# Loads, first event, fold banks and last product rearranged in a conditioned attention and feed-forward kernel

## The edit

The condition numbers and the mixing weights were one array, loaded by ScalarE's queue. Now the numbers alone (27 columns) are the first transfer in SyncE's queue, ahead of the token rows, and the weights (`w_cond`) come by ScalarE's queue. The keys and values of head group 0 come in one transfer, and one event scales tokens, keys and values, where values had an event of their own; TensorE computes this event after all four `mix` tiles instead of after three. VectorE finds the scale of the first queries before it takes the low part of the first keys. Eight filler matmuls instead of five stand before the first keys. In the fold, RANK goes to `pD[0]` and SUM to `pD[1]`, the large products alternate in `pP`. At the end the last dense product comes as the fourth in a row, and the last two quarters of the product with the folded matrix run output part by output part, each closed by its low-rank matmul.

```diff
-    WARM, WARM_LONG, WARM_KEYS = 5, 4, 5
+    WARM, WARM_LONG, WARM_KEYS = 5, 4, 8
...
-        EVENTS = {"first": (("x", "k"), NT + 1), "v0": (("v",), 2), "q0": (("q",), 3), "kv1": (("kv",), 2), "q1": (("q",), 3), "d0": (("d",), 3)}
+        EVENTS = {"first": (("x", "kv"), NT + 1), "q0": (("q",), 3), "kv1": (("kv",), 2), "q1": (("q",), 3), "d0": (("d",), 3)}
...
+        def fold_bank(c):
+
+            return {RANK: pD[0], SUM: pD[1]}[c] if c in (RANK, SUM) else pP[(number("fold", 0) + c) % 2]
...
+            sp.dma_start(num[:, :], numbers).then_inc(s["num_in"], 16)
             for n in range(NT // 2):
                 sp.dma_start(XN[:, 2 * n:2 * n + 2, :], x_rows[n, :, :, :]).then_inc(x_in[n], 16)
-            sp.dma_start(RQ[:, 0, 0, :], w_heads[0, 0, :, 0, :]).then_inc(s["k_in"], 16)
-            sp.dma_start(RQ[:, 0, 1, :], w_heads[0, 0, :, 1, :]).then_inc(rq_in[0][0], 16)
             for j in range(2):
                 for k in range(PAIRS):
-                    if j + k > 0:
-                        load_head(j, k)
+                    load_head(j, k)
...
-            act.dma_start(num[:, :], numbers).then_inc(s["num_in"], 16)
+            act.dma_start(wcond[:, :], w_cond).then_inc(s["wcond_in"], 16)
...
-            act.wait_ge(s["scaled"], event_number("v0") + 1)
-            act.activation(WQ[0][:, 0, 1, :], RQ[:, 0, 1, :], ACT.Copy, scale=scale["v0", "v"])
-            act.activation(RQ[:, 0, 1, :], RQ[:, 0, 1, :], ACT.Copy, scale=scale["v0", "v"]).then_inc(s["v0_scaled"], 1)
+            act.activation(WQ[0][:, 0, 1, :], RQ[:, 0, 1, :], ACT.Copy, scale=scale["first", "kv"])
+            act.activation(RQ[:, 0, 1, :], RQ[:, 0, 1, :], ACT.Copy, scale=scale["first", "kv"]).then_inc(s["v0_scaled"], 1)
...
-            dve.wait_ge(s["k_in"], 16)
-            absmax(bmax["first", "k"][:, 0:1], RQ[:, 0, 0, :]).then_inc(s["bmax_done"], 1)
             dve.wait_ge(s["hot_ready"], 4 + NT // 2)
             dve.tensor_tensor(bmax["first", "x"][:, 0:NT], xrow[:, :], wrow[:, :], ALU.mult).then_inc(s["bmax_done"], 1)
-            dve.wait_ge(*landed(("w", 0, 0)))
-            absmax(bmax["v0", "v"][:, 0:1], RQ[:, 0, 1, :]).then_inc(s["bmax_done"], 1)
+            pair_max(("w", 0, 0))
             scales("first")
-            dve.tensor_scalar(WQ[0][:, 0, 0, :], RQ[:, 0, 0, :], scale["first", "k"], None, ALU.mult).then_inc(s["k0_hi"], 1)
+            dve.tensor_scalar(WQ[0][:, 0, 0, :], RQ[:, 0, 0, :], scale["first", "kv"], None, ALU.mult).then_inc(s["k0_hi"], 1)
             dve.wait_ge(s["k0_hi"], 1)
-            low(WQ[0][:, 1, 0, :], RQ[:, 0, 0, :], WQ[0][:, 0, 0, :], "first_lo", scale["first", "k"])
-            mixed_low(0)
-            scales("v0")
-            for n in range(1, NT):
+            low(WQ[0][:, 1, 0, :], RQ[:, 0, 0, :], WQ[0][:, 0, 0, :], "first_lo", scale["first", "kv"])
+            for n in range(NT):
                 mixed_low(n)
             pair_max(("w", 0, 1))
             pair_max(("w", 0, 2))
-            projected(0, KT)
             chained(dve.tensor_scalar(pxs[:, :], power["first", "x"], EVICT ** -1 / WSCALE ** 2, None, ALU.mult))
             scales("q0")
+            projected(0, KT)
...
+            pe.wait_ge(s["wcond_in"], 16)
...
-                bank_free("fold", ic)
-                base, ffn, dst = WQ[FB % 2], WQ[FQ % 2], pP[number("fold", ic) % 2]
+                if ic in (RANK, SUM):
+                    pe.wait_ge(s["x2_done"], (KV - 1) * NC)
+                elif ic < 2:
+                    pe.wait_ge(s["p_lo"], number("fold", 0) - 1 + ic)
+                else:
+                    pe.wait_ge(s["p_lo"], number("fold", ic - 2) + 1)
+                base, ffn, dst = WQ[FB % 2], WQ[FQ % 2], fold_bank(ic)
...
+                if i == KV - 1 and c < 2:
+                    pe.wait_ge(s["p_lo"], number("fold", (RANK, SUM)[c]) + 1)
...
-            for n in range(NT - 1):
+            for n in range(NT):
                 mix(n)
             bound("first")
-            mix(NT - 1)
-            bound("v0")
             for n in range(WARM_KEYS):
...
+            def ranked(oc):
+                mm(pY[oc][:, :], BST[:, oc * P:(oc + 1) * P], LOWT[:, :], start=False, stop=True).then_inc(s["y_done"], 1)
+
+            for c in range(NC):
                 dense(end, c)
             pe.wait_ge(s["p_lo"], len(product_of))
-            pe.wait_ge(s["x_lo"], 1)
-            for oc in range(NC):
-                feed_forward(0, oc)
-            dense(end, 3)
-            pe.wait_ge(s["x_lo"], 2)
-            for oc in range(NC):
-                feed_forward(1, oc)
-            low_rank()
-            pe.wait_ge(s["x_lo"], 3)
-            for oc in range(NC):
-                feed_forward(2, oc)
+            for ic in range(2):
+                pe.wait_ge(s["x_lo"], ic + 1)
+                for oc in range(NC):
+                    feed_forward(ic, oc)
+                if ic == 0:
+                    low_rank()
             pe.wait_ge(s["low_copied"], 1)
             pe.wait_ge(s["ident_ready"], 1)
             for n in range(NT):
                 last = mm(low_turned[:, n * P:(n + 1) * P], LOWS[:, n, :, :].rearrange("p j r -> p (j r)"), ident[:, :],
                           start=True, stop=True)
             last.then_inc(s["low_t"], 1)
-            pe.wait_ge(s["x_lo"], NC)
-            feed_forward(NC - 1, 0)
-            feed_forward(NC - 1, 1)
-            pe.wait_ge(s["lowt_lo"], 1)
-            ranked(0, True)
-            ranked(1, True)
-            for oc in (2, 3):
-                ranked(oc, False)
-                feed_forward(NC - 1, oc)
+            for oc in range(NC):
+                for ic in (2, 3):
+                    pe.wait_ge(s["x_lo"], ic + 1)
+                    feed_forward(ic, oc)
+                if oc == 0:
+                    pe.wait_ge(s["lowt_lo"], 1)
+                ranked(oc)
```

More of the change, by code:

```diff
@@ L49, in build_program @@
     w_rank = ext("w_rank", [P, E])
-    numbers = ext("numbers", [P, B + 3 + RC + NQ * S], i32)
+    numbers = ext("numbers", [P, B + 3 + RC], i32)
+    w_cond = ext("w_cond", [P, NQ * S])
     label_rows = ext("label_rows", [P, B], i32)
@@ L81, in build_program @@
         smax, ssum, srec = (sb(n, [P, B]) for n in ("smax", "ssum", "srec"))
-        num = sb("num", [P, B + 3 + RC + NQ * S], i32)
-        wcond = num[:, B + 3 + RC:].bitcast(f32)
+        wcond = sb("wcond", [P, NQ * S])
+        num = sb("num", [P, B + 3 + RC], i32)
         hot_cond = sb("hot_cond", [P, B])
@@ L142, in scale_event @@
             if i == 0:
-                return ("first", "k"), ("q0", "q"), ("v0", "v")
+                return ("first", "kv"), ("q0", "q"), ("first", "kv")
             if i == 1:
@@ L160, in build_program @@
         low_part, low_turned = pP[1], pP[0]
-        names = """num_in k_in fsc_in label_in la_in bias_in xt_in out_done
+        names = """num_in wcond_in fsc_in label_in la_in bias_in xt_in out_done
             warm_ready ones_ready clear_done ident_ready mask_ready pool_turn chain
@@ L240, in heads @@
             return ap.rearrange("p (g t) -> p g t", g=G)
+        def fold_bank(c):
+            return {RANK: pD[0], SUM: pD[1]}[c] if c in (RANK, SUM) else pP[(number("fold", 0) + c) % 2]
         def projection(i, t):
-            src = pP[number(i, t) % 2]
+            src = fold_bank(t) if i == "fold" else pP[number(i, t) % 2]
             if i == "fold":
@@ L416, in projected @@
                         act.wait_ge(s["undo_ready"], 1)
-                    src = pP[number(i, t) % 2][:, :]
+                    src = fold_bank(t)[:, :]
                     if t == SUM:
@@ L586, in projected @@
                         rows = slice(j * R, (j + 1) * R)
-                        ins = dve.tensor_tensor(BST[rows, :], pP[number(i, t) % 2][rows, :], BST[rows, :].bitcast(f32),
+                        ins = dve.tensor_tensor(BST[rows, :], fold_bank(t)[rows, :], BST[rows, :].bitcast(f32),
                                                 ALU.subtract)
@@ L591, in projected @@
                 if i == "fold" and t == RANK:
-                    low(RHL[:, 1, :], pP[number(i, t) % 2][:, :], RHL[:, 0, :].bitcast(f32), "p_lo", fold_undo[:, 1:2])
+                    low(RHL[:, 1, :], fold_bank(t)[:, :], RHL[:, 0, :].bitcast(f32), "p_lo", fold_undo[:, 1:2])
                     return
@@ L861, in mix @@
                 last.then_inc(s["c_done"], 1)
-            maxima_at = {"first": 2, "v0": 3, "q0": 5, "kv1": 6, "q1": 8, "d0": 10}
+            maxima_at = {"first": 2, "q0": 4, "kv1": 5, "q1": 7, "d0": 9}
             for j in range(2, KV):
-                maxima_at[j] = 10 + 5 * (j - 2) + 3
+                maxima_at[j] = 9 + 5 * (j - 2) + 3
                 maxima_at[f"d{j - 1}"] = maxima_at[j] + (4 if j == KV - 1 else 2)
@@ L1055, in feed_forward @@
                 for w, h in HL:
[L1056 to L1059, removed]
+                    mm(pY[oc][:, :], MHL[:, w, ic, oc * P:(oc + 1) * P], XHL[:, h, ic, :],
```

(7 more changed lines are left out.)

## The program it belongs to

```python
def reference(x, cond, label, cond_w, w_qkv, w_dense, W, lora_A, lora_B, ffn_q, scale, zero, bias):
    c = einsum('bct,bcd->bdt', x, cond_w[cond])          # 32 x 32 mixing of the sequence, one of 16 matrices
    q, k, v = split(c @ w_qkv.T)                         # 4096, 1024, 1024
    attn = softmax(causal(q @ k.T / sqrt(128))) @ v      # within each sequence of 32 tokens
    x = x + attn @ w_dense.T
    base = x @ W.T
    delta = (x @ lora_A[label]) @ lora_B.T * 0.5
    return x + (base + delta) @ (scale * (ffn_q - zero)).T + bias
```

## Where the time went without the edit

| | before |
|---|---|
| median of 3 runs | 293.11 us (292.82 to 294.86) |
| profiled execution, its own time | 296.39 us |
| its span, slowest core / cores 0 to 3 | 294.6 us / 286.3 to 289.0 us |
| TensorE matmul busy | 279.4 us (95%) |
| VectorE, ScalarE, GpSimd busy | 209.8, 157.5, 144.1 us |
| chain that ended last | PE 79%, DVE 13%, ACT 2%, issue 2%, DMA 2% |
| landing of the numbers after their issue | 5.1 us (77.5 KB) |

### One profiled run, no edit

The page is one execution under the profiler, slowest core; times in us unless marked ns, Lnnn a source line. Parts: engine busy times, 40 slices in busy tenths (PEclk is TensorE's granted clock), DMA queues, the critical chain, the costliest instruction groups (busy, mean ns, idle before and its releaser), DMA issues.

```text
span 294.6 us, 5770 instructions; the slowest of 8 cores (286.3 to 294.6 us)
## 1 busy us (share of the span) xinstructions
PE 279.4 (95%) x2400; PEld 147.2 (50%) x2400; DVE 209.8 (71%) x362; ACT 157.5 (53%) x204; POOL 144.1 (49%) x104
## 2 busy tenths in 40 slices
PE   4988999999999999999999999999999899989993
PEld 1873444634446444554446444644464464434672
DVE  0797878997788587857685769687968968733413
ACT  2157657476828382828473845485456599622110
POOL 4012442229626952595249742984197567404410
PEclk9999889998999898989898889898989998999998
DMA  6995840316222403150406030003640000000004
GB/s 184 339 317 182 269 150 2 121 70 199 61 100 73 142 29 117 59 157 2 145 10 204 2 127 18 0 2 103 220 144 2 0 2 0 2 0 0 2 2 142
DMA packets 8521, 27.26 MB, mean 93 GB/s; under 512 B 1328, under 2 KB 1712, under 8 KB 8368
## 3 DMA queue, kind: packets, MB, share of 16 engines
q1 hardware_dynamic: 8352, 26.82, 28.5%
q10 hardware_dynamic: 144, 0.08, 0.1%
HBM read 25.85 MB, written 1.05 MB: 91 GB/s over the span
## 4 chain that ended last, share of the span: by engine, by line
PE 79%; DVE 13%; ACT 2%; issue 2%; DMA 2%; DVEq 0%
PE pP L911 33%; PE pD L986 26%; PE pP L898 6%; PE pP L946 3%; DVE AHL L604 2%; DVE BM L532 2%; PE pS L958 2%; PE pA L1056 2%; DMA num<-numbers 2%; PE pS L974 2%; PE pA L859 1%; PE pS L1056 1%; PE pT L1056 1%; DVE CHL L652 1%; DVE QHL L538 1%
## 5 line engine op out<-in xcount | busy, mean ns | idle before, releaser
L911 PE MATMUL pP<-CHL,WQ 128*128 128x512 f16 x468 | 113.7, 404 | 1.9 <-DVE WQ L538 1.2
L986 PE MATMUL pD<-AHL,WD 128*128 128x512 f16 x384 | 90.3, 394 | 0.6 <-issue 0.6
L355 POOL TENSOR_TENSOR WQ<-RQ,WQ 128x1024 f16<-128x1024 f32 (+1 forms) x27 | 56.3, 2097 | 66.4 <-ACT RQ L409 66.3
L911 PEld LDWEIGHTS pP<-CHL,WQ 128*128 128x128 f16 x468 | 46.3, 102 | 60.7 <-issue 29.3
L986 PEld LDWEIGHTS pD<-AHL,WD 128*128 128x128 f16 x384 | 37.4, 100 | 47.5 <-issue 15.0
L355 POOL TENSOR_TENSOR WD<-RD,WD 128x1024 f16<-128x1024 f32 x16 | 34.1, 2132 | 33.4 <-ACT RD L409 33.4
L407 ACT ACTIVATE WQ<-RQ,SC 128x1024 f16<-128x1024 f32 (+1 forms) x27 | 30.3, 1123 | 9.4 <-DVE SC L562 9.4
L538 DVE SCALAR_TENSOR_TENSOR QHL<-pP,QHL 128x512 f16<-128x512 f32 x32 | 22.1, 689 | 18.0 <-ACT QHL L427 17.7
L532 DVE TENSOR_REDUCE BM<-RQ 128x1 bf16<-128x1024 f32 (+1 forms) x30 | 34.6, 1162 | 0.3
L611 DVE SCALAR_TENSOR_TENSOR X<-pD,undo,X 128x512 f32<-128x512 f32 x32 | 23.6, 739 | 13.2 <-PE pD L986 13.2
L409 ACT ACTIVATE RQ<-RQ,SC 128x1024 f32<-128x1024 f32 (+1 forms) x27 | 30.2, 1119 | 0.0
(11 more groups left out here) (128 smaller groups left out, 303.3 us busy)
## 6 DMA issues: line engine op xcount, KB each, us to landing
RQ<-w_heads SPq DMA_DIRECT2D x23, 512.0 KB, 3.8
RD<-w_dense SPq DMA_DIRECT2D x16, 512.0 KB, 3.3
XN<-x_rows SPq DMA_DIRECT2D x2, 512.0 KB, 5.2
X<-x_cols SPq DMA_DIRECT2D x1, 1024.0 KB, 17.5
RQ<-w_base SPq DMA_DIRECT2D x2, 512.0 KB, 5.4
RQ<-q_ffn SPq DMA_DIRECT2D x2, 512.0 KB, 4.0
out<-XN SPq DMA_DIRECT2D x3, 256.0 KB, 2.8
RQ<-w_heads SPq DMA_DIRECT2D x2, 256.0 KB, 7.1
```

Source lines behind the costliest of these rows:

```text
L355: pool.tensor_tensor(part(pair, 1), raw(pair), part(pair, 0), ALU.subtract).then_inc(s["w_lo"], 1)
L911: last = mm(pP[number(i, t) % 2][:, :], head_piece(i, t, w, c), CHL[:, h, c, :], start=(c == 0 and w + h == 0), stop=(c == NC - 1 and w == 1))
L986: last = mm(pD[c % 2][:, :], WD[i % 2][:, w, c, g * P:(g + 1) * P], AHL[:, h, g, :], start=(g == 0 and w + h == 0), stop=(g == G - 1 and w ...
```

## Expected

It took TensorE as busy almost without a break, so gains at the start or in the fold should pass through to the end: 293.1 - 1.6 (fold) - 0.3 (start) - 0.3 (end) = 290.9 us, range 289.6 to 292.4.

## Timing with the edit

Faster: a run takes 1.1% less time than it did.

The changed kernel took 290.5 us in the median of 4 runs (289.53 to 291.08), the kernel before 293.56 us in its runs beside them: ratio 0.9887, 95% interval 0.9839 to 0.9936, so 3.3 us less by the ratio. On a second chip, on which both kernels are about 4% faster, the same pair took 278.83 and 282.82 us: ratio 0.9859, 0.9844 to 0.9874, or 4.0 us less. By drain the text means the stretch of the fourth row, from the start of VectorE's last two adds to the end of the span.

A forecast was written before the change was run, and what follows sets the result against it.

The forecast's parts named there:

- the three terms: Forecast gains in the fold (1.6 us), at the start (0.3 us) and at the end (0.3 us).
- the third: At the start: 0.3 us of gain taken from terms of both signs.
- the fold: In the fold, the surest part: both TensorE waits go with the small products in banks of their own, 1.6 us.
- the end: Last product: third output part leaves about a microsecond earlier, fewer bytes in flight after the last adds, 0.3 us gained.
- the start: Up to the first products: earlier selection and one event fewer, against waiting for the fourth token tile; 0.3 us gained.
- the two idle times shown: In the fold, TensorE waits 0.39 us before the third large product and 1.19 before the last; both go, 1.6 us.
- the selection: At the start: with the numbers loaded first, it is made while the first products' weights are on their way, about 0.6 us.
- an event that goes: At the start: the second event, three dependent small operations, disappears from VectorE, about 0.6 us gained.
- a fourth tile before the event: At the start: the first event now waits for the fourth token tile, 1.14 us lost.
- the bad case: At the start: token rows land a microsecond later behind the numbers, more products run slowly; time about 294.0 us.
- The terms of the joint event: At the start: 1.14 us lost waiting for the fourth token tile, about 0.6 us gained as the second event disappears.
- The strongest way to a slower kernel: At the start: more mixing products at the slow pace and later token rows, first event 2.5 us late, about 294.0 us.

## Looking back

### Why the prediction was right, and where its terms were off

The time was forecast at 290.9 us, a gain of 2.2 us; measured were 290.5 us and a ratio of 0.9887 (0.9839 to 0.9936), a gain of 3.3 us, and on a second chip 0.9859 (0.9844 to 0.9874), 4.0 us. So the time came nearer than the gain, because the kernel before took 293.56 us in these runs and not 293.1. The direction and the range held. Two of the three terms were too small, and the reasoning of the third was wrong though its sum came out. By the traces the fold gives 2.0 us, the end 1.1 and the start about 0.25, 3.3 us together; the 4.0 us timed on the second chip (3.6 to 4.4 by its interval) are more than that, and the difference stays open.

The main cause is the fold. It has four large products and two small ones, and as all six took turns in two banks, each large product could start only when VectorE had read the product two places before it; three times TensorE had to wait for that. The forecast took 1.6 us from the two idle times shown (0.39 us before the third large product, 1.19 before the last). With the new banks alone in the old kernel the ratio was 0.9932 (0.9915 to 0.9949), 1.9 us, and the stretch from the start of the fold to the first product with the folded matrix fell from 22.09 to 20.08 us on all eight cores, 2.0 us. The mechanism was right, the size 0.4 us short. One part was a third wait for which no idle time is shown: the large product behind the rank product started 0.94 us after it and now starts 0.76 us after it. The other part is that a matmul's modelled end reaches past the moment at which the next one can start (twelve of them are busy for 2.75 us, but in an unbroken block the next twelve start 2.59 us after the first): with idle times of 0.35 and 1.19 us shown, the starts moved together by 0.51 and 1.34. The Trainium skill, "TensorE: Matmul & The Clock Gate", section "Step-by-step: what each phase is for", says that back to back the drain of one matmul overlaps the fill of the next, and that an isolated matmul cannot hide its drain. The trace agrees as far as it goes, with 0.15 to 0.16 us more for each break than the idle time shown.

The end was forecast at 0.3 us, by fewer bytes in flight behind the last adds. That is the right cause, sized a third of what it is. From the start of the last adds to the end of the span the five profiled kernels with the old order take 4.69 us in the mean (their means 4.43 to 5.15), the four with the new order 3.62 (3.46 to 3.78): 1.1 us. TensorE itself gains nothing there: from the start of the fold to the start of the last adds it takes 39.8 us with either order and the old banks. The last two transfers, 128 KB each, land 2.0 to 2.4 us after their issue over the cores of the changed kernel and 2.7 to 3.6 us over those of the kernel before. With all outputs held back to one burst in the changed kernel, the stretch grew from 3.5 to 6.8 us, 1.6 of it by later issues and the rest by later landing. By timing, the new order alone gave 0.9978 (0.9953 to 1.0003), which does not show a gain by itself, and taking it out of the changed kernel cost 1.7 us (0.9919 against 0.9859); the 1.1 us of the traces lies between them.

The start was forecast at 0.3 us, from 0.6 us for the selection and 0.6 for an event that goes, against 1.14 for a fourth tile before the event. The sum is about right, by luck: 0.9988 (0.9971 to 1.0005) for the new start alone, 0.25 us on the average core in the traces, and nothing on the last core of a profile. The step that failed is that the start goes on waiting for the selection and the weights. The selection moved from between 5.5 and 7.7 us to 3.97 us on nearly all cores, far more than 0.6. The token rows, of which the forecast said only that they might land late in the bad case, became what the start waits for: TensorE is idle 2.6 us for them on the slowest core. So the mixing begins only 1.5 us earlier in the mean of the profiles (7.4 instead of 8.9 us). With the numbers and the weights loaded apart and the numbers first, and nothing else changed, the first query product comes at 22.2 us instead of 23.0 in the mean of the cores (ratio 0.9975, 0.9953 to 0.9998). The terms of the joint event were not bad: it costs 1.1 us before the event, as forecast, and gives back 1.0 us behind it, where 0.6 were forecast. Then 0.28 us goes into a longer wait of the first scores for the low part of the queries, which the forecast did not have.

The weights of the selection, 64 KB by ScalarE's queue, landed 2.0 to 2.9 us after their issue, where the 77.5 KB by the same queue before took 4.1 to 6.3. Two things changed for them, the smaller array and the token rows, which are issued at 1.16 us instead of 0.73, behind the numbers; no run tells which of the two did it. The Trainium skill, "Trainium Kernel Development and Optimization", section "Key Constraints", says that transfers issued by the different engines run on the same 16 DMA engines and interleave. In line with that, moving the numbers to another queue did not bring the token rows earlier: they landed 4.7 to 6.9 us after their issue over the cores of the kernel before and 5.6 to 8.5 us in the changed one.

The strongest way to a slower kernel was said to be sixteen products at the slow pace behind token rows that land a microsecond later. The token rows did land later, and on single cores the whole of it happened: core 4 waited for the tokens until 9.36 us, its first sixteen products took 3.76 us, and its first event came at 15.47 us, 2.4 us later than in the profile of before. But the slow pace did not become more common (over 3.4 us for these sixteen on 10 of 40 cores with the new start, on 6 of 32 with the old one), and the fold gave 2.0 us to every core and the end 1.1 in the mean.

### What to carry to other kernels

Measure what a wait costs from start to start, against the same pair of instructions where they run without a break; here the idle time shown left out 0.15 us for each break, and one wait of 0.18 us entirely. When a transfer is brought forward, look up which transfer ends last once it is there, on every core: here the small arrays came 2 us or more earlier, the token rows took over at once, and 0.8 us was left at the first query product. At the end of a kernel, let the outputs leave at a distance (here 1.6 us for 256 KB instead of 0.6 to 0.9) and not together, even if the engine that computes them ends no earlier.

### What was not expected of the hardware

- The first sixteen products run at one of two paces or between them, and the idle time before them does not tell which. After 2.72 us on core 4 of the changed kernel they took 3.76 us, and after 0.48 us on core 5 of another of its executions 3.69 us; but after 2.01 us on core 0 of the kernel with the early numbers alone 2.02 us. The granted clock reads 1.00 in all three stretches, so that column does not tell the paces apart, and what sets them stays open:

```profile
9.36 3.76 PE L857 MATMUL pA<-bd,XN 128*128 128x128 f32 x16 [2.72 <-DMA XN<-x_rows]
...
6.93 3.69 PE L857 MATMUL pA<-bd,XN 128*128 128x128 f32 x16 [0.48 <-DMA XN<-x_rows]
...
8.46 2.02 PE L862 MATMUL pA<-bd,XN 128*128 128x128 f32 x16 [2.01 <-DMA XN<-x_rows]
```

- The chips differ more than the kernels do: 293.56 us at mean granted clocks of 0.93 to 0.96 on the first, 282.8 us on the second and third, where the profiled cores have 0.985 to 1.000. The ratios of the two kernels on the first two (0.9887 and 0.9859) agree within their intervals.
- On these two chips the stretch from the first query product to the start of the fold repeats to within 0.08 us over all cores and kernels with the same start (212.01 and 212.29 us). What differs from core to core is the arrival of the first transfers and the time from the last adds to the end.
